# Fused audio tower kernel: down products of the expert stage from halves of the third weights, and another order of its first loads

**Profile.** The page is one execution under the profiler, slowest core; times in us unless marked ns, Lnnn a source line. Parts: engine busy times, 40 slices in busy tenths (PEclk is TensorE's granted clock), DMA queues, the critical chain, the costliest instruction groups (busy, mean ns, idle before and its releaser), DMA issues. The chain is left out here.

```text
span 1374.3 us, 33148 instructions
## 1 busy us (share of the span) xinstructions
PE 1304.3 (95%) x10531; PEld 1033.3 (75%) x10532; DVE 814.4 (59%) x1722; ACT 776.2 (56%) x3019; POOL 560.3 (41%) x678
## 2 busy tenths in 40 slices
PE   6999999999999979999999999998199999999997
PEld 5998888988888757777777777776166666666665
DVE  5645555445554558888888888986433343443443
ACT  6767677676676548777777777776022222222221
POOL 2556554544545222224444444445413333333333
PEclk9999999999999989999999999998599999999999
DMA  7144333433222224443453333435986555655655
GB/s 281 51 160 129 122 114 107 133 103 114 92 99 99 93 62 156 156 130 142 166 180 121 132 123 130 138 110 168 328 267 111 105 100 102 105 100 101 106 100 78
DMA packets 82751, 179.26 MB, mean 130 GB/s; under 512 B 11296, under 2 KB 12832, under 8 KB 82080
## 3 DMA queue, kind: packets, MB, share of 16 engines
q1 hardware_dynamic: 49840, 98.33, 21.4%
q0 software_dynamic: 23024, 60.86, 19.4%
q10 hardware_dynamic: 9840, 19.48, 5.1%
HBM read 93.93 MB, written 89.49 MB: 133 GB/s over the span
## 5 line engine op out<-in xcount | busy, mean ns | idle before, releaser
L1662 POOL DMA_INDIRECT out<-d_y,d_idx_out x71 | 110.7, 1559 | 251.6 <-DMA out<-d_y,d_idx_out 174.9
L1071 ACT ACTIVATE b_probs<-ab_bank,b_neg_max 128x128 f32<-128x128 f32 x512 | 181.4, 399 | 31.4 <-DVE b_neg_max L1186 31.4
L266 ACT ACTIVATE a_probs<-ab_bank,a_neg_max 128x64 f32<-128x64 f32 x512 | 152.6, 406 | 76.8 <-DVE a_neg_max L363 76.8
L1785 PE MATMUL d_bank<-halves,d_xg_T_hi 128*128 x568 | 185.5, 408 | 2.3 <-DVE d_xg_T_lo L1721 2.3
L456 PE MATMUL ab_bank<-a_x_hi,wqkv_hi 128*128 128x256 f32 x512 | 144.8, 283 | 12.3 <-DVE wqkv_lo L315 9.8
L456 PE MATMUL ab_bank<-a_x_hi,wqkv_lo 128*128 128x256 f32 x512 | 144.5, 282 | 0.0
L456 PE MATMUL ab_bank<-a_x_lo,wqkv_hi 128*128 128x256 f32 x512 | 144.5, 282 | 0.0
L1725 DVE TENSOR_TENSOR d_hidden<-d_gate,d_bank 128x256 f32<-128x256 f32 x71 | 29.9, 421 | 187.9 <-ACT d_gate L1606 187.9
L266 ACT ACTIVATION_READ_ACCUMULATOR a_probs<-ab_bank,a_neg_max 128x1 f32 x512 | 138.4, 300 | 0.0
L259 ACT ACTIVATE a_k_blk<-ab_bank,a_bqk_sb 32x256 f32<-32x256 f32 x256 | 119.3, 466 | 32.8 <-PE ab_bank L456 29.6
L954 POOL TENSOR_TENSOR b_rstd<-b_var,b_minus_half 128x1 f32<-128x1 f32 x63 | 35.3, 560 | 248.5 <-DVE b_var L1145 213.5
(11 more groups left out here) (241 smaller groups left out, 3447.1 us busy)
## 6 DMA issues: line engine op xcount, KB each, us to landing
r_xrows<-xs_dram ACTq DMA_DIRECT2D x67, 260.5 KB, 2.8
halves<-halves_dram SPq DMA_DIRECT2D x16, 1024.0 KB, 11.1
a_x_raw<-x_pairs SPq DMA_DIRECT2D x16, 512.0 KB, 4.2
weights_arena<-w POOLq DMA_DIRECT2D x32, 256.0 KB, 3.3
h_dram<-h_out SPq DMA_DIRECT2D x32, 256.0 KB, 2.0
next_h<-h_dram SPq DMA_DIRECT2D x32, 256.0 KB, 3.0
h1b_dram<-h1b_out SPq DMA_DIRECT2D x32, 256.0 KB, 4.2
halves_dram<-chunk_hi POOLq DMA_DIRECT2D x32, 256.0 KB, 2.3
```

The source lines that it names most:

```text
L266: last = nc.scalar.activation(probs[a][:, h, :], bank[2 * a + i][:, (h % 8) * SEG:(h % 8 + 1) * SEG], ACT.Exp, bias=neg_max[a][:, h:h + 1] ...
L1071: last = nc.scalar.activation(probs[:, g, j, :], bank[g][:, j * P:(j + 1) * P], ACT.Exp, bias=neg_max[:, h:h + 1], accum_out=sums[:, h:h + 1])
L1662: pool.indirect_dma_start(out_dram, bass.IndirectOffsetOnAxis(idx_out[slot][:, 0:1], 0), y[par][:], None, compute_op=ALU.add).then_inc(add ...
L1785: last = nc.tensor.matmul(bank[2 + par][:], x[:, kt], w, start=n == 0, stop=n == 3 * KT - 1)
```

**Old kernel.**

| | before |
|---|---|
| time, median of 3 | 1374.97 us (1374.4 to 1375.34) |
| profiled execution: time, span | 1375.8 us, 1374.3 us |
| mean granted TensorE clock | 0.98 |
| busy: PE, VectorE, ScalarE, GpSimd | 95%, 59%, 56%, 41% |
| PE busy in 790 to 860 us (causal loop) | 69.86 of 70 us |
| PE busy in 900 to 1100 us (end of the loop, start of the experts) | 164.49 of 200 us |
| PE busy in 1100 to 1374 us (experts) | 266.97 of 274 us |
| DMA share in the same three stretches | 0.37, 0.64, 0.59 |

**Task.**

```python
logits = xf @ router_w.T                                  # xf: (4096, 512), normed rows
topk_vals, topk_idx = jax.lax.top_k(logits, 2)
topk_weights = jax.nn.softmax(topk_vals, axis=-1)
gate = jax.nn.silu(jnp.einsum('nd,edf->enf', xf, w1))     # 8 experts, 512 -> 256
value = jnp.einsum('nd,edf->enf', xf, w2)
expert_out = jnp.einsum('enf,efd->end', gate * value, w3) # 256 -> 512: the down products
out = sum over the two experts of a token of expert_out * topk_weights
```

**Modification.** The third weights are split into a high half and the rest, and each down product becomes three fp32r products (high by high, high by low, low by high). In the causal loop, at tiles 13 to 28, GpSimd casts one chunk of 128 x 512 per tile and subtracts it; the high halves stay in SBUF, the low ones go to DRAM. SyncE loads the raw chunks and stores the low ones. In the expert stage the low halves are loaded per expert into two places, each when the expert two before it is done. VectorE also subtracts the high half of the transposed hidden rows. SyncE waits for the halves of experts 0 to 3, then reads and issues the first four block loads one by one, then writes four pads, and GpSimd writes the other four behind its scatters; the low third weights of the first two experts are loaded after all row scatters, and the halves of experts 4 to 7 after those. One of the early `load_half` moves from the loop to its end. The diff, cut:

```diff
+        w3_dram, w3_hi, w3_lo_dram, chunk_raw, chunk_lo = w3_parts
+        w3_in, w3_hi_done, w3_lo_done, w3_lo_stored = (tile0[n] for n in ("next_h1_in", "chunk_hi_done", "chunk_lo_done", "wb0_in"))
...
+            def store_w3_low(c):
+                sp.wait_ge(w3_lo_done, NTILE + c + 1)
+                sp.sem_inc(r["held"], 1)
+                sp.dma_start(w3_lo_dram[bass.ds(c, 1)].rearrange("o p n -> (o p) n"), chunk_lo.bitcast(F32)).then_inc(w3_lo_stored, 16)
+
+            def load_w3(c):
+                sp.dma_start(chunk_raw, w3_dram[bass.ds(c, 1)].rearrange("o p n -> (o p) n")).then_inc(w3_in, 16)
...
-                if t < 8:
+                if t < 7:
...
-                for e in {9: (0, 1)}.get(t, (t - 8,)):
-                    sp.dma_start(w3_load[0][:, e], w3_load[1][:, e]).then_inc(consts_in, 16)
+                if t > 12:
+                    store_w3_low(t - 13)
+                if t > 11:
+                    load_w3(t - 12)
...
+                    store_w3_low(4 * u + (k - 13))
+                    load_w3(4 * u + (k - 12))
...
+                if t == 28:
+                    store_w3_low(2 * NE - 1)
...
-            for e, half in ((2, 1), (3, 0), (3, 1)):
+            sp.wait_ge(w3_lo_stored, 16 + 16 * 2 * NE)
+            for e, half in ((2, 0), (2, 1), (3, 0), (3, 1)):
                 load_half(sp, halves, halves_dram, halves_in, e, half)
...
+            def split_w3(c):
+                pool.wait_ge(w3_in, 16 + 16 * (c + 1))
+                pool.sem_inc(pool_held, 1)
+                pool.wait_ge(w3_lo_stored, 16 + 16 * c)
+                pool.sem_inc(pool_held, 1)
+                pool.tensor_copy(w3_hi[:, bass.ds(c * D, D)], chunk_raw).then_inc(w3_hi_done, 1)
+                pool.wait_ge(w3_hi_done, NTILE + c + 1)
+                pool.sem_inc(pool_held, 1)
+                pool.tensor_tensor(chunk_lo, chunk_raw, w3_hi[:, bass.ds(c * D, D)].bitcast(F32), ALU.subtract).then_inc(w3_lo_done, 1)
...
                 known_scatter(i - 10)
+                if i > 12:
+                    split_w3(i - 13)
...
+                    split_w3(4 * u + (k - 13))
...
+                if i == 28:
+                    split_w3(2 * NE - 1)
...
-        hidden_T = sb("hidden_T", [P, 2, P])
+        hidden_T_hi, hidden_T_lo = sb("hidden_T_hi", [P, 2, P], F32R), sb("hidden_T_lo", [P, 2, P], F32R)
+        w3_lo = r["xrows"][:].rearrange("p a n -> p (a n)")[:, 4 * XROW:4 * XROW + 2 * EXP3]
+        first_after = sb("first_after", [1, NE], U32)
...
-
-        def write_pads(engine, experts):
-            engine.wait_ge(tables_known, 1)
-            for e in experts:
-                at = engine.value_load(pads_at[0:1, e:e + 1], min_val=0, max_val=NE * CAP - P)
-                engine.dma_start(xs_dram[bass.ds(at, P), :], pads[2 * P:3 * P, :]).then_inc(r["pads_in"], 16)
 
         @block.sync
         def _(sp):
-            write_pads(sp, range(2))
-            sp.wait_ge(tables_known, 4)
-            at = [sp.value_load(rows_4at[0:1, b:b + 1], min_val=0, max_val=NSLOT - P) for b in range(4)]
-            landed = [sp.value_load(landed_4[0:1, b:b + 1], min_val=1, max_val=2) for b in range(4)]
-            for b in range(4):
-                sp.wait_ge(r["rows_landed"], landed[b])
-                sp.sem_inc(sp_held, 1)
-                sp.dma_start(xg[b], xs_dram[bass.ds(at[b], P), :]).then_inc(xg_in[b], 16)
             for e in range(4):
                 sp.wait_ge(halves_in[e], 2 * 16)
                 sp.sem_inc(experts_loaded, 1)
+            sp.wait_ge(tables_known, 4)
+            for b in range(4):
+                at = sp.value_load(rows_4at[0:1, b:b + 1], min_val=0, max_val=NSLOT - P)
+                landed = sp.value_load(landed_4[0:1, b:b + 1], min_val=1, max_val=2)
+                sp.wait_ge(r["rows_landed"], landed)
+                sp.sem_inc(sp_held, 1)
+                sp.dma_start(xg[b], xs_dram[bass.ds(at, P), :]).then_inc(xg_in[b], 16)
+            for e in range(4):
+                at = sp.value_load(pads_at[0:1, e:e + 1], min_val=0, max_val=NE * CAP - P)
+                sp.dma_start(xs_dram[bass.ds(at, P), :], pads[2 * P:3 * P, :]).then_inc(r["pads_in"], 16)
+
+            def load_w3_low(e):
+
+                place = w3_lo[:, (e % 2) * EXP3:(e % 2 + 1) * EXP3]
+                sp.dma_start(place.rearrange("p (k n) -> p k n", k=2), w3_lo_dram[2 * e:2 * e + 2].rearrange("k p n -> p k n")).then_inc(halves_in[e], 16)
+
+            for j in range(4):
+                sp.wait_ge(r["scattered"][j], 32 * (6 if j == 0 else 8 if j == 1 else 9))
+                sp.sem_inc(sp_held, 1)
+            for e in range(2):
+                load_w3_low(e)
+            for e in range(2):
+                sp.wait_ge(halves_in[e], 3 * 16)
+                sp.sem_inc(w3_lo_loaded, 1)
             for e in range(4, NE):
                 for half in range(2):
                     load_half(sp, halves, halves_dram, halves_in, e, half)
             for e in range(4, NE):
                 sp.wait_ge(halves_in[e], 2 * 16)
                 sp.sem_inc(experts_loaded, 1)
+            for e in range(2, NE):
+                used = sp.value_load(first_after[0:1, e - 2:e - 1], min_val=1, max_val=NBLOCK + 1)
+                sp.wait_ge(down_full, used)
+                sp.sem_inc(sp_held, 1)
+                load_w3_low(e)
+                sp.wait_ge(halves_in[e], 3 * 16)
+                sp.sem_inc(w3_lo_loaded, 1)
...
-            write_pads(act, range(2, NE))
...
-                nc.scalar.copy(hidden_T[:].rearrange("p k t -> p (k t)"), bank[4][:, 0:PAIR]).then_inc(hidden_T_taken, 1)
+                nc.scalar.copy(hidden_T_hi[:].rearrange("p k t -> p (k t)"), bank[4][:, 0:PAIR]).then_inc(hidden_T_hi_done, 1)
...
+            pool.wait_ge(tables_known, 1)
+            for e in range(4, NE):
+                at = pool.value_load(pads_at[0:1, e:e + 1], min_val=0, max_val=NE * CAP - P)
+                pool.dma_start(xs_dram[bass.ds(at, P), :], pads[2 * P:3 * P, :]).then_inc(r["scattered"][0], 16)
             for j in range(4):
-                pool.wait_ge(r["scattered"][j], 32 * (6 if j == 0 else 8 if j == 1 else 9))
+                pool.wait_ge(r["scattered"][j], 32 * 6 + 16 * (NE - 4) if j == 0 else 32 * 8 if j == 1 else 32 * 9)
                 pool.sem_inc(pool_held, 1)
-            pool.wait_ge(r["pads_in"], 16 * (1 + NE + SPARE + NE))
+            pool.wait_ge(r["pads_in"], 16 * (1 + SPARE + 4))
...
+            V.tensor_scalar(first_after[:], last_b[0:1, :], 1.0, None, ALU.add)
...
+            def hidden_low(b):
+                dve.wait_ge(hidden_T_hi_done, b + 1)
+                V.tensor_tensor(hidden_T_lo[:].rearrange("p k t -> p (k t)"), bank[4][:, 0:PAIR], hidden_T_hi[:].rearrange("p k t -> p (k t)").bitcast(F32), ALU.subtract).then_inc(hidden_T_taken, 1)
...
-                dve.wait_ge(down_full, b + 1)
+                dve.wait_ge(down_full, b + 2)
...
+                if down:
+                    hidden_low(b - 1)
...
+            pe.sem_inc(down_full, 1)
...
+                pe.wait_ge(w3_lo_loaded, e + 1)
+                n = 0
                 for ft in range(2):
-                    last = nc.tensor.matmul(bank[6 + par][:], hidden_T[:, ft], w3[:, bass.ds(e * EXP3 + ft * D, D)], start=ft == 0, stop=ft == 1)
+                    w_hi = w3_hi[:, bass.ds(e * EXP3 + ft * D, D)]
+                    w_lo = w3_lo[:, bass.ds((e % 2) * EXP3 + ft * D, D)].bitcast(F32R)
+                    for h, w in ((hidden_T_hi, w_hi), (hidden_T_hi, w_lo), (hidden_T_lo, w_hi)):
+                        last = nc.tensor.matmul(bank[6 + par][:], h[:, ft], w, start=n == 0, stop=n == 5)
+                        n += 1
                 last.then_inc(down_full, 1)
...
-        w3 = arena[:, 0:NE * EXP3]
+        w3_hi = nc.alloc_sbuf_tensor_at("w3_hi", [P, NE * EXP3], F32R, offset=base)[:]
+        w3_lo_dram = nc.dram_tensor("w3_lo_dram", (2 * NE, P, D), F32).ap()
         halves = nc.alloc_sbuf_tensor_at("halves", [P, NE, 2, EXP12], F32, offset=base + 4 * NE * EXP3)[:]
```

More of the change, by code:

```diff
@@ L77, in dilated_attention @@
         chunk_raw, chunk_hi, chunk_lo = chunk_parts
-        consts_in, zeroed, scaled_bias = sem("consts_in"), sem("zeroed"), sem("scaled_bias")
+        consts_in, zeroed = sem("consts_in"), sem("zeroed")
         w_in = [sem(f"w_in{c}") for c in range(5)]
         early_in = sem("early_in")
-        wb_in = [sem(f"wb_in{c}") for c in range(3)]
+        wb_in = [tile0["wb0_in"]] + [sem(f"wb_in{c}") for c in range(1, 3)]
         wb_hi_done, wb_split = sem("wb_hi_done"), sem("wb_split")
@@ L92, in dilated_attention @@
         out_full, h1_done = sem("out_full"), sem("h1_done")
-        next_h1_in = sem("next_h1_in")
+        next_h1_in = tile0["next_h1_in"]
         pool_held = pe_held = held
         h1b_done, last_taken = sem("h1b_done"), sem("last_taken")
-        chunk_in, chunk_hi_done, chunk_lo_done, chunk_stored = sem("chunk_in"), sem("chunk_hi_done"), sem("chunk_lo_done"), sem("chunk_stored")
```

(30 more changed lines are left out.)

**Estimate beforehand.** The prediction took TensorE to bound the expert stage, at 5.16 us per block. Its sum was 1375 - 23 (down products) - 7 (start) + 5 (causal loop) = 1350 us, range 1339 to 1362 us.

**After the run.** Change in run time: +1.0%.

| | before | after |
|---|---|---|
| time, median | 1374.68 us | 1389.95 us |
| ratio to before | 1 | 1.0103, 95% interval 1.0088 to 1.0117 |
| span of the profiled execution | 1374.3 us | 1386.9 us |

The change makes the kernel slower by 1%, where 1350 us was forecast. The page of the kernel after: shares of busy time, and the chain that ended last by line.

The account below looks back on a forecast made before the run.

Parts of the forecast that it names:

- should cost nothing: Causal loop and expert stage: the extra stores and loads, 8 MB spread over both, were to add no time.
- the gain at the first block: Start of the expert stage: first block load issued some 3 to 4 us earlier, block 0 about 7 us earlier.
- 0.32 us less per block, over 71 blocks about 23 us: Expert stage: six products at 0.233 us, 1.40 us, replace down products of 1.72 us in each block.
- TensorE as the only limit: Expert stage: TensorE goes from block to block without a gap, 5.16 us per block, and is the bound.
- the extra subtraction: Expert stage, VectorE: about 0.4 us, falling in the 2.8 us of up products and not waited for.
- Block 0 about 7 us earlier: Expert stage's start: block loads issued one by one, other weights queued behind, so the first block comes about 7 us sooner.
- forecast to be there in time: Expert stage's start: low third weights arrive before the first down product, with little to spare, after all row scatters.
- 0.3 us a tile, 5 us in all: Causal loop, 16 tiles: loss counted for GpSimd's added cast and subtraction, because TensorE depends on GpSimd in turn.
- GpSimd's idle time: Causal loop: about 4 us idle before each rstd should absorb most of the added 2.1 us per tile, 34 us in all.

**Why the prediction was wrong.**

The kernel took 1389.95 us where 1350 us was forecast, 40 us more, and slower than before instead of faster. The difference of the two profiled spans, 12.6 us, is made up as follows, read from the starts of the same instruction in both traces (the parts are rounded, and the last block's end is 0.1 us shorter):

| part | forecast | measured |
|---|---|---|
| down and up products, 70 periods of 5.165 us, now 5.00 | -23 | -11.8 |
| start: first instruction of the block tables to the first hidden rows, 26.4 us, now 17.9 | -7 | -8.6 |
| causal loop and its end, up to those tables | +5 | +10.4 |
| serial loads of low weights in the middle of the experts | 0 | +12.0 |
| long periods of blocks 2 to 7 | 0 | +10.8 |

**The main cause** is two waits that the forecast did not have, together 22.8 us, as much as the whole gain expected of the down products (0.9 us of them is the first down product's wait for its low weights). The forecast said that the extra stores and loads "should cost nothing", and of the new order of loads it counted only the gain at the first block; that is the first step that failed. The first wait: the low third weights have two places, and each expert's load waits for the expert two before, as if every expert had blocks. Four of the eight have none with these inputs, so three loads of 5.0, 4.0 and 3.3 us ran one after the other while TensorE stood still, for 10.5 us, and its next six products took 1.5 us longer at a granted clock of 0.50; loading only the used experts took 12.3 us off. The second wait: the 8 MB of weight halves for experts 4 to 7 were moved behind the low weights, so that their burst met the first output scatters. Under the burst a scatter lands after 8.1 us instead of 4.7, and of the first four each waits for the one before; either moving the burst to block 12 (10.1 us) or letting the first scatters overlap (9.5 us) took this away. The Trainium skill, page "DMA: Bandwidth & Descriptors", section "Issuing engines are not separate DMA queues", says that the transfers of all issuing engines share the same 16 DMA engines and interleave; the later landings agree with it.

**"0.32 us less per block, over 71 blocks about 23 us", with TensorE as the only limit.** The down products did shrink from 1.72 to 1.40 us, but the period only by 0.165 us. The second step that failed is that nothing else would become the limit: the extra subtraction did hide in the up products, but the older chain from the last up product over the gate, the high half and the low half of the next rows had only about 0.2 us of slack, and became the limit. With the next rows' high and low halves each made in two pieces, so that the up products could start on the first, the period fell to 4.84 us and the kernel took 8.0 us less.

**"Block 0 about 7 us earlier."** This held within the stage (8.6 us): the first block load left 4.9 us sooner after the tables were known, where 3 to 4 were forecast, and landed after 3.8 us instead of 8.0. But the low weights, forecast to be there in time, came 0.9 us after the first down product was due.

**"0.3 us a tile, 5 us in all" in the causal loop.** It was 0.45 us a tile, 7.3 us, and by another mechanism than the one named, that TensorE waits for GpSimd. GpSimd's idle time did take up its added work; but VectorE was held up while GpSimd split the third weights in SBUF (its instruction for `b_y_lo` took 1262 ns instead of 742, and one of the two for `b_xn` 619 instead of 540; the other, 958 instead of 729, lies beside GpSimd's older `b_rope_s`, at a shifted time), and VectorE is busy for 85% and more of that loop. With the split moved about 3 us earlier in the tile, ahead of the row scatter, where VectorE reads PSUM, `b_y_lo` took 741 ns, the two for `b_xn` 540 and 778 ns, and the kernel 6.9 us less. The Trainium skill, page "SBUF — State Buffer", section "Who interferes with whom", says that a VectorE instruction with two SBUF inputs contends with a GpSimd instruction that reads SBUF, and that one with at most one SBUF input outside the two-port modes does not. The traces agree on the first; on the second they agree for `b_xT_lo`, which has one input in SBUF and took 690 ns also beside the moved split, while `b_xn`, with one tensor input in SBUF, did lengthen, and no trace shows in which mode it runs.

**At the loop's end** the forecast had nothing, and about 4 us were lost; the loop itself had begun about 1 us earlier, so that 7.3 + 4 - 1 gives the 10.4 us of the table. The last output store before the stage boundary landed after 12.1 us instead of 9.3, behind four loads of 1 MB instead of three, and the boundary waits for it. The last block of wide products ran at a granted clock of 0.50, the lower of the two levels (1.2 of 2.4 GHz, 0.63 us each), to the end; in the kernel before the second half of them ran at 1.00, and they took 1.4 us less in all. No run took the moved load back, so that the fourth load caused this is not shown by a run of its own.

**That the extra stores and loads would cost nothing** failed by the waits that they brought and by what they did to the order of the other loads, not, as far as the runs show, by their bytes: with the unused loads skipped, the burst later, the split first and the rows split in halves, the kernel with the same down products takes 1349.4 us. That this is so near the forecast 1350 us is in part chance: by its profile the start gained 9.4 us instead of 7, the loop and its end cost 2.0 instead of 5, and the blocks gained 20.8 instead of 23. What the forecast missed is the schedule around the down products, not their price.

**What to carry to other kernels.**

- Where data decide how much work each unit has, walk through the schedule with units that have none: a double buffer that steps by the unit's number makes empty ones pay their loads one after the other (12 us here).
- When a stage gets shorter, add up the second longest chain from its own start times, not only the step that you lengthen; and ask what a moved burst will meet, above all a chain in which each transfer waits for the one before.
- Put GpSimd work on SBUF beside VectorE work that reads PSUM; 2 us of GpSimd cost 0.45 us per tile in one place and next to nothing 3 us earlier.

**What the runs showed of the hardware.**

- VectorE's `SCALAR_TENSOR_TENSOR` with two SBUF inputs of 128x512 rose from 0.74 to between 1.27 and 1.62 us beside a GpSimd subtraction in SBUF of 1.28 us, and took 0.74 or 0.93 us where it met only a GpSimd cast. A `TENSOR_SCALAR` of the same size (`b_xn`) went from 0.54 to 0.83 us beside the cast. `b_xT_lo`, which has one input in PSUM, took 690 ns throughout, also beside cast and subtraction with the split moved.
- Under 8 loads of 1 MB, issued within 14 us, a block load of 260.5 KB landed after 6.0 us instead of 2.7, and an accumulating scatter after 8.1 instead of 4.7 us (both figures are medians).
- After TensorE had stood still for 10.5 us its next six products took 2.92 us instead of 1.40, at a granted clock of 0.50 (1.2 of 2.4 GHz); from 1217.7 us on it was 1.00 again.
- Reading two registers on SyncE and issuing one block load took 1.9 to 2.3 us per block, by the starts 989.66, 991.94 and 993.86 us.
